# Reordering VectorE work in a fused RWKV6 and ternary-FFN kernel: where the layernorm statistics, the residual adds and the second state stand

**Trace summary.** How to read it: one execution, slowest core, us unless ns; L and a number is a source line. 1 busy time by engine, 2 the same in 40 slices (tenths; PEclk the granted TensorE clock), 3 DMA queues, 4 the chain that set the end, 5 groups by cost and what they waited for, 6 DMA issues and landing times.

```text
span 2481.6 us, 43290 instructions; the slowest of 8 cores (2459.8 to 2481.6 us)
## 1 busy us (share of the span) xinstructions
PE 2212.9 (89%) x15746; PEld 1168.7 (47%) x15746; DVE 1540.6 (62%) x2740; ACT 960.4 (39%) x1534; POOL 173.2 (7%) x304
## 2 busy tenths in 40 slices
PE   3488888888887777878999999999999999999998
PEld 1355555555554444554444444444444444444443
DVE  4677877887777788865545454545454545454542
ACT  3266666656676566662212121212121212121210
POOL 1011111111221222210000000000000000000000
PEclk9699998999988888988999999999999999999999
DMA  9967776664766675585231312121222222222221
GB/s 188 153 172 179 196 187 179 191 188 108 181 180 164 181 190 168 179 254 151 48 73 43 73 43 72 44 68 47 64 51 64 51 64 52 62 52 59 56 60 42
DMA packets 300769, 284.07 MB, mean 114 GB/s; under 512 B 240912, under 2 KB 245264, under 8 KB 300560
## 3 DMA queue, kind: packets, MB, share of 16 engines
q1 hardware_dynamic: 262992, 155.46, 26.7%
q0 software_dynamic: 37568, 125.85, 18.6%
HBM read 184.79 MB, written 46.14 MB: 93 GB/s over the span
## 4 chain that ended last, share of the span: by engine, by line
PE 67%; DVE 10%; DMA 7%; issue 6%; ACT 4%; DVEq 3%; ACTq 2%; SPq 1%; POOL 0%; POOLq 0%
PE ps L1235 33%; PE ps L1246 18%; PE ps L981 4%; PE ps L996 4%; DVE mix L673 2%; DVE bst L640 1%; PE ps L1037 1%; ACTq L476 1%; PE ps L1147 1%; DMA d<-q 1%; DMA stg<-wvt 1%; DMA stg<-wdt 1%; PE ps L1016 1%; PE ps L1065 1%; DVEq L641 1%
## 5 line engine op out<-in xcount | busy, mean ns | idle before, releaser
L559 ACT ACTIVATE sil<-ps,dqg 128x512 f32<-128x512 f32 x256 | 175.7, 689 | 894.4 <-PE ps L1235 893.0
L1235 PE MATMUL ps<-wg_s,hqT 128*128 128x512 fp8e4 x2048 | 483.8, 379 | 3.3 <-DVE xres L780 1.8
L1235 PE MATMUL ps<-wu_s,hqT 128*128 128x512 fp8e4 x2048 | 483.8, 379 | 0.0
L1246 PE MATMUL ps<-wd_s,gqT 128*128 128x512 fp8e4 x2048 | 448.7, 380 | 7.1 <-DMA gqT<-gqb 7.1
L914 DVE SCALAR_TENSOR_TENSOR gu<-ps,dqu,sil 128x512 f32<-128x512 f32 x256 | 192.0, 750 | 313.6 <-PE ps L1235 231.9
L1246 PEld LDWEIGHTS ps<-wd_s,gqT 128*128 128x128 bf16 x2048 | 200.6, 98 | 250.1 <-issue 9.5
L1235 PEld LDWEIGHTS ps<-wg_s,hqT 128*128 128x128 bf16 x2048 | 199.8, 98 | 246.7 <-issue 7.3
L1235 PEld LDWEIGHTS ps<-wu_s,hqT 128*128 128x128 bf16 x2048 | 200.4, 98 | 241.6
L981 PE MATMUL ps<-Ww,mix 128*128 128x512 bf16 x512 | 161.2, 473 | 114.5 <-DVE sf L755 78.5
L673 DVE SCALAR_TENSOR_TENSOR mix<-dx,cf_s,xT 128x256 bf16<-128x256 bf16 x512 | 214.2, 480 | 2.7 <-PE ps L981 0.4
L941 DVE SCALAR_TENSOR_TENSOR x<-ps,dqd,x 128x1024 f32<-128x1024 f32 x32 | 41.1, 1284 | 248.0 <-PE ps L1246 248.0
(11 more groups left out here) (109 smaller groups left out, 2644.2 us busy)
## 6 DMA issues: line engine op xcount, KB each, us to landing
stg<-wgt POOLq DMA_DIRECT2D x64, 512.0 KB, 6.1
stg<-wut POOLq DMA_DIRECT2D x64, 512.0 KB, 6.6
stg<-wdt POOLq DMA_DIRECT2D x64, 512.0 KB, 5.4
xin<-x SPq DMA_DIRECT2D x32, 512.0 KB, 7.1
xres<-x SPq DMA_DIRECT2D x32, 512.0 KB, 7.5
x<-xres SPq DMA_DIRECT2D x32, 512.0 KB, 4.0
x<-x SPq DMA_DIRECT2D x32, 512.0 KB, 4.1
out<-x SPq DMA_DIRECT2D x32, 512.0 KB, 3.2
```

The costliest lines, as they stand in the source:

```text
L559: sc.activation(sil[fc % 2][:], bank(fc % 2), AF.Silu, scale=dqg[:, g % 2:g % 2 + 1]).then_inc(s_sil, 1)
L1235: i = t.matmul(bank(b), hqT[g % 2][:, kc, :], w[:, kc, fc * 512:(fc + 1) * 512], start=(kc == 0), stop=(kc == 7))
L1246: i = t.matmul(bank(4 + hf), gqT[:, kc, :], wd[:, kc, hf * 512:(hf + 1) * 512], start=(kc == 0), stop=(kc == 31))
```

**Starting point.**

| what | value |
| --- | --- |
| median of 3 runs | 2484.66 us (2482.75 to 2486.31) |
| the profiled execution's own time | 2483.11 us |
| its span, slowest core (core 5) | 2481.6 us (cores: 2459.8 to 2481.6) |
| busy of the span | PE 2212.9 (89%), DVE 1540.6 (62%), ACT 960.4 (39%) |
| stretch 300 to 400 us (sums) | PE 88.52, DVE 77.85, ACT 66.15 of 100 us, granted PE clock 0.93 |
| stretch 800 to 900 us (quantising) | PE 74.98, DVE 83.92, ACT 58.17 of 100 us, granted PE clock 0.89 |

**Reference program.**

```python
def step(s, rkvw):                                   # 16 heads, DH = 64, over time
    r_t, k_t, v_t, w_t = rkvw
    bonus = jnp.exp(u + k_t)[..., :, None] * v_t[..., None, :]
    o_t = jnp.einsum('bhi,bhij->bhj', r_t, s + bonus)
    s = jnp.exp(w_t)[..., None] * s + k_t[..., :, None] * v_t[..., None, :]
    return (s, o_t)
# xr, xk, xv, xw = tm * x + (1 - tm) * x_prev; r = sigmoid(xr Wr), k = xk Wk, v = xv Wv
# w = -softplus(-(xw Ww)) - 1e-4; o = groupnorm(o) * r; attention = o Wo

x = x + rwkv6(layernorm(x))                          # x: 16 x 2048 x 1024
x = x + bitlinear_ffn(layernorm(x))                  # inner 4096, ternary weights from
                                                     # mean |w|, int8 activations
```

**Patch.** Only the order of VectorE's stream changes; operations, operands and semaphores stay. The layernorm statistics of tile m+2 (`ln_stats`) go from behind `times_b` to the head of part b, ahead of the first k pair. The four residual adds (`o_add`) stand in a row, where an r mix and a chunk stood between each two. `state(m, 1)` goes from the head of part a, behind all r mixes and three chunks, to behind the first two r mixes and the first of these chunks.

```diff
@@ part_a(n) @@
                 for c in range(4):
-                    state(n, c + 1)
+                    if c >= 1:
+                        state(n, c + 1)
                     kind, a = "kkvv"[c], 4 * (c % 2)
@@ part_b(n) @@
                 m = n + 1
+                if 0 <= n and m + 2 < NT:
+                    ln_stats(m + 2)
                 if m < NT:
                     ak_pair(m, 0)
...
                     times_b(m)
                     if n < 0:
                         mask(m, 1)
-                    if m + 2 < NT:
+                    if n < 0:
                         ln_stats(m + 2)
                     q_chunk(n)
                     if m + 1 < NT:
                         delta(m + 1)
                         mix("w", m + 1, 0, 8)
...
                         mask(m, 1)
                     for u in range(4):
                         o_add(n, u)
+                    for u in range(4):
+                        if u == 1 and m < NT:
+                            state(m, 1)
                         if m + 1 < NT:
                             mix("r", m + 1, 2 * u, 2 * u + 2)
                         if u < 3:
                             q_chunk(n)
-                elif m + 1 < NT:
+                else:
                     mix("r", m + 1, 0, 8)
+                    state(m, 1)
```

**Predicted.** In the attention, TensorE waits for VectorE's second scores and state, delayed only by VectorE's order. About 39 us (statistics) and 31 us (state) make 70 us; less about 8 us given back, forecast 2422 us, range 2398 to 2450.

**Outcome.** New time over old: 0.9777, so faster.

The changed kernel takes 2426.34 us (median of 3 runs, 2425.94 to 2430.86) against 2484.66 us before, 58.3 us less: a ratio of 0.9777, 95% interval 0.9759 to 0.9795. Times and ratios, here and in the experiments, are of undisturbed runs only; with one disturbed run counted in, the kernel of the third experiment takes 2410 us, the figure that the last expectation names.

A forecast was written before the change was run, and what follows sets the result against it.

The forecast's parts named there:

- Statistics, 3.07 us in 13 tiles, 39 us: Attention, head of part b: statistics leave the path to the second scores and fit VectorE's idle 4.33 us; about 39 us.
- the way to end slower: Statistics push each first k pair by 1 us, earlier chunks only wait; 16 tiles lose 1 us each: 2500 us; slower 0.03.
- State, 31 us of the 44.4 us waited: Quantising tiles: second state starts about 5 us after the scores instead of 13.1, ahead of TensorE's need; 31 us less.
- the longest wait, 13.5 us: TensorE's longest wait for the state in the attention, left out of the 31 us as perhaps of another kind.
- summing tiles gain nothing from the state: Attention's summing tiles: TensorE hardly waits for the state there, so the earlier state gains nothing.
- About 8 us given back, because chunks wait more in shorter tiles: Attention tiles 3 to 8 us shorter: chunks keep buffers, loads and stores, some waits return; about 8 us taken off.
- A steadier clock worth a few us: A steadier TensorE in the attention may keep its clock higher; worth a few us.

The follow-up runs named there:

- the third experiment: The changed kernel with the four adds back between r mixes and chunks, second state still early; 2406.65 us, ratio 0.9696 to the kernel before.
- the last expectation: Expectation for the changed kernel with SyncE holding its two x1 stores until r mixes are done; that run measured 2413.61 us, ratio 0.9721.

**Why the prediction was right, and where it was off.**

The forecast was 2422 us, range 2398 to 2450; 2426.34 us were measured, 58.3 us less than before. The main cause is that TensorE no longer waits so long for what VectorE's order delayed: with the statistics moved alone the kernel took 37.6 us less (2444.17 us), and TensorE's waits for the second scores fell from 75.5 to 51.1 us on the slowest cores; with the second state early as well, the adds still spread, it took another 37.5 us less (2406.65 us), and TensorE's waits for states fell from 41.5 to 9.9 us (medians of the cores). The row of four adds, the third part of the change, gave about 16.8 us of that back.

- **Statistics, 3.07 us in 13 tiles, 39 us.** Right: 37.6 us with that part alone. They fit the idle time at the head of part b: behind them VectorE's first two products of the k pair (`rt` and `kt`) still wait for ScalarE, 0.31 and 2.26 us in a quantising tile of the changed kernel. So the way to end slower, by which the statistics push the first k pair, did not happen.
- **State, 31 us of the 44.4 us waited.** Right in its mechanism: with the adds spread, 37.5 us. The two intervals leave some 9 us either way, so that this is more than 31 us is not shown. On the slowest core TensorE then waits for no state in the tiles that quantise; the 9.2 us that are left are in the last tile. The forecast left the longest wait, 13.5 us, out as perhaps of another kind. It was of the same kind: in the last tile the second state stood behind the last chunks. Since the move the third state stands there instead, and TensorE waits 5.2 us for it with the adds spread, and 10.3 us in the changed kernel, after a chunk's wait of 6.02 us for its store. That summing tiles gain nothing from the state did not quite hold: with it early and the adds spread they were 1.2 us shorter than with the statistics alone (56.8 and 58.0 us), for which no run here gives the reason.
- **About 8 us given back, because chunks wait more in shorter tiles.** This step failed in its cause, and was too small. With the adds spread the quantising tiles are shorter still (61.8 against 63.9 us), and VectorE waits only 9.4 us for weight stores (median of the cores), as little as before (10.1 us); with the adds in a row it waits 32.3 us. The row lets SyncE issue two 512 KB stores and two 512 KB loads within 3.2 us, just ahead of the 128 KB weight stores that VectorE's next chunks wait for; three of these took 7.8 to 11.0 us, where one before the transfers took 2.1 us. With VectorE's order left alone and only the two large stores held back (by about 5 and 7 us in a quantising tile), the waits fell to 13.5 us and the time to 2413.61 us. The prediction counted the adds as four operations ahead of the state, and not what their end sets off on another engine's queue. That is not the whole cost: the summing tiles, which store no weights, were also longer with the adds in a row (58.2 against 56.8 us), and this part stays open.
- **A steadier clock worth a few us.** The mean granted clock of the slowest core rose from 0.946 to 0.958 and TensorE's busy time for the same matmuls fell by 14.2 us. This is part of the gains above, since TensorE runs slower after its long waits, and was not measured by itself. In the kernel before, behind a wait of 8.61 us for the second scores, eight w matmuls took 3.57 us at a granted clock of 0.50, the lower of its two levels, and the next eight 1.90 us at 1.00.

That the total came within 5 us of the forecast is partly luck: by the medians the state's move brought more than counted (37.5 against 31 us), and more was given back, from another cause (16.8 against about 8 us), and the two errors offset each other. The order in which the parts are added may matter too: by the medians the early state is worth 37.5 us with the adds spread and 45.1 us with them in a row (58.3 less 13.2). This difference is not clear of the noise, but the waits point the same way: with the state late, TensorE waits 41.5 us for states with the adds spread and 58.9 us with them in a row, where the late state stands behind the slow stores as well. Put together with the old place of the statistics, adds and state brought a gain that is not clear of the noise (ratio 0.9977, 0.9944 to 1.001); whether, and why, the statistics' move makes them worth more was not settled.

**What to carry to other kernels.**

In an in-order stream, look for work whose data are ready long before the place where it stands, and move it to where the engine is idle anyway; the price can be read from the idle time in front of the rows there. Move what a busier engine waits for ahead of anything that can block on a transfer. And before operations are gathered into a row, look at what their end releases on other queues: spread out or started later, the same transfers cost little; issued at once, just ahead of small stores that the stream itself was about to wait for, they made it wait.

**What the runs showed of the hardware.**

Small transfers took longer beside large ones issued on another engine's queue: a 128 KB store from GpSimd's queue took 7.79 us, issued 0.5 us after SyncE had put out 2 MB, and the next two took 11.0 and 9.4 us; a store of the same kind 11 us earlier, with SyncE quiet and GpSimd's own loads following it in the same way, took 2.1 us. The page "DMA: Bandwidth & Descriptors" of the Trainium skill says, in its section on queues, rings and completion order, that each DMA engine takes turns between the queues it has work for, a packet at a time. The trace agrees in so far as the two queues' transfers were under way together, the small store landing after 7.79 us while SyncE's four transfers of that stretch had median times to landing of 10.6 us (stores) and 15.3 us (loads); the turns themselves show in no run here. Which queue took how much of the delay was not measured.
